# Seven PSUM banks for the half steps, and group scores from pair sums on GpSimd, in a Mamba and mixture-of-experts kernel

### Which function is being tuned?

```python
scores = sigmoid(x @ gate_w.T)                    # 64 experts
scores_for_choice = scores + gate_bias[None, :]
grp = scores_for_choice.reshape(T, 8, 8)          # 8 groups of 8 experts
group_scores = sum(top_k(grp, 2)[0], axis=-1)     # the two best of each group
gidx = top_k(group_scores, 4)[1]                  # four groups stay
masked = where(group is kept, scores_for_choice, 0)
idx = top_k(masked, 8)[1]                         # eight experts
w = 2.5 * scores[idx] / sum(scores[idx])
out = sum_e w_e * (silu(x @ Wg_e.T) * (x @ Wu_e.T)) @ Wd_e.T + shared expert
```

### What was edited?

From half step 10 on, the bank comes from a ring of seven (0, 1, 5, 3, 6, 4, 7); each step waits for the last step that used its bank, or for the last reader of what was in it. The first three full steps wait for the last half steps of their own banks. For the two best of each group, the tree of maxima and minima on VectorE is replaced: GpSimd adds the bias and forms the sums of all 28 pairs of a group's 8 scores, and VectorE takes the largest of the 28. The routing that is left on VectorE goes between products in one or two pieces per step.

```diff
-NHB = 4
-PIECES = 2
+TWICE = (3, 9, 10)
+HALF_BANK = [(4, 7, 3, 6)[i % 4] for i in range(10)] + [(0, 1, 5, 3, 6, 4, 7)[i % 7] for i in range(14)]
...
+            def tree():
+                pt = pool.tensor_tensor
+                ch = choice.rearrange("p t (g e) -> p (t g) e", g=NG)
+                pool.wait_ge(rows_in, 16)
+                pool.wait_ge(scores_ready, 1)
+                pt(choice, scores, bc(rows[:, ROW_GB:ROW_GB + E], 1, BT), ALU.add).then_inc(tree_link, 1)
+                pool.wait_ge(tree_link, 1)
+                first = 0
+                for apart in range(1, EPG):
+                    n = EPG - apart
+                    ins = pt(pairs[:, :, first:first + n], ch[:, :, 0:n], ch[:, :, apart:EPG], ALU.add)
+                    first += n
+                ins.then_inc(tree_link, 1)
+            tree()
...
-                act.activation(s_t[i % 2][:, 0:L], half_ps[i % NHB][:, 0:L], ACT.Silu).then_inc(half_s, 1)
+                act.activation(s_t[i % 2][:, 0:L], half_ps[i][:, 0:L], ACT.Silu).then_inc(half_s, 1)
...
-                dve.wait_ge(scores_ready, 1)
-                step = routed(tt(choice[:, own, :], scores[:, own, :], bc(rows[:, ROW_GB:ROW_GB + E], 1, BT), ALU.add))
-                yield
-                dve.wait_ge(route_link, step)
-                tt(h1, ch[:, :, 0:4], ch[:, :, 4:8], ALU.max)
-                step = routed(tt(l1, ch[:, :, 0:4], ch[:, :, 4:8], ALU.min))
...
-                step = routed(tt(k3, m3, k3, ALU.max))
-                yield
-                dve.wait_ge(route_link, step)
-                step = routed(tt(g1, h3, k3, ALU.add))
+                dve.wait_ge(tree_link, 2)
+                step = routed(dve.tensor_reduce(g1, pairs, X, ALU.max))
                 yield
...
-            half_hidden(9)
-            take(routing, 4)
-            half_hidden(10)
-            take(routing, 2)
-            half_hidden(11)
+            half_hiddens(9, SPLIT)
...
-                take(routing, PIECES)
+                take(routing, (e > 0) + (e in TWICE))
...
+            def last_half(i, banks=None):
+                banks = banks or (HALF_BANK[i],)
+                return max([k for k in range(min(i, HALVES)) if HALF_BANK[k] in banks], default=-1)
...
-                if i >= NHB:
-                    pe.wait_ge(half_a, i - NHB + 1)
+                if last_half(i) >= 0:
+                    pe.wait_ge(half_a, last_half(i) + 1)
+                elif HALF_BANK[i] == 1:
+                    pe.wait_ge(x2_kept, S)
+                elif HALF_BANK[i] == 5:
+                    pe.wait_ge(x3lo_ready, S)
...
-                        pe.wait_ge(half_a, (HALVES - 4, HALVES - 3, HALVES)[f])
+                        pe.wait_ge(half_a, last_half(HALVES, ((5, 0), (1, 4), (7, 6))[f]) + 1)
```

More of the change, by code:

```diff
@@ L183, in bidirectional_mamba_moe @@
         g8_t, grepl = cut(BT, NG), cut(BT, NG)
-        t1h, t1l = cut(BT * NG, 4), cut(BT * NG, 4)
-        t2h, t2a, t2l, t2b = (cut(BT * NG, 2) for _ in range(4))
-        t3h, t3a, t3b, gs = (cut(BT * NG, 1) for _ in range(4))
+        pairs, gs = cut(BT * NG, EPG * (EPG - 1) // 2), cut(BT * NG, 1)
         m8, den = cut(BT, 8), cut(BT)
@@ L208, in bidirectional_mamba_moe @@
         x3_ps, logit_ps, rw_ps, x2_ps = (bank[2][:, L:2 * L], bank[5][:, 0:L]), bank[2], bank[2], bank[2]
-        half_ps = (bank[4], bank[7], bank[3], bank[6])
+        half_ps = [bank[b] for b in HALF_BANK]
         gate_ps, up_ps, down_ps = (bank[5], bank[1], bank[7]), (bank[0], bank[4], bank[6]), bank[3]
@@ L242, in bidirectional_mamba_moe @@
             sem(n) for n in ("logits_ready", "scores_ready", "route_link", "rw_ready", "rwT_ready"))
+        tree_link = sem("tree_link")
         gate_ready, up_ready, s_ready, a_ready, h_ready, hhi_ready, lop_ready, lov_ready, down_done = (
@@ L720, in half_hidden @@
                 s = i // SPLIT
-                dve.tensor_tensor(a_t[i % SPLIT][:, s * L:s * L + L], half_ps[i % NHB][:, L:2 * L], s_t[i % 2][:, 0:L], ALU.mult).then_inc(half_a, 1)
+                dve.tensor_tensor(a_t[i % SPLIT][:, s * L:s * L + L], half_ps[i][:, L:2 * L], s_t[i % 2][:, 0:L], ALU.mult).then_inc(half_a, 1)
             def half_hiddens(a, b):
@@ L761, in route @@
                 ch = choice[:, own, :].rearrange("p t (g e) -> p (t g) e", g=NG)
[L762 to L765, removed]
-                dve.wait_ge(scores_ready, 1)
-                step = routed(tt(choice[:, own, :], scores[:, own, :], bc(rows[:, ROW_GB:ROW_GB + E], 1, BT), ALU.add))
-                yield
-                dve.wait_ge(route_link, step)
-                tt(h1, ch[:, :, 0:4], ch[:, :, 4:8], ALU.max)
-                step = routed(tt(l1, ch[:, :, 0:4], ch[:, :, 4:8], ALU.min))
-                yield
-                dve.wait_ge(route_link, step)
[L776 to L788, removed]
-                step = routed(tt(k3, m3, k3, ALU.max))
-                yield
-                dve.wait_ge(route_link, step)
-                step = routed(tt(g1, h3, k3, ALU.add))
+                g1 = gs.rearrange("p n o -> p (n o)")
+                g2 = g1.rearrange("p (t g) -> p t g", t=BT)
+                dve.wait_ge(tree_link, 2)
+                step = routed(dve.tensor_reduce(g1, pairs, X, ALU.max))
                 yield
@@ L1136, in half_step @@
                 elif i > 0:
-                    pe.wait_ge(l_ready, (0, D + 1, 0, U)[i])
+                    pe.wait_ge(l_ready, (0, D + 1, 0, U)[min(i, 3)])
                 own = slice(s * L, s * L + L)
                 for kind in range(2):
-                    ins = three(half_ps[i % NHB][:, kind * L:kind * L + L], w_of(kind, p), x3_hi[:, own], x3_lo[:, own], True, True)
+                    ins = three(half_ps[i][:, kind * L:kind * L + L], w_of(kind, p), x3_hi[:, own], x3_lo[:, own], True, True)
                 ins.then_inc(half_ready, 1)
```

### Where does the old version spend its time?

The page is one execution under the profiler, slowest core; times in us unless marked ns, Lnnn a source line. Parts: engine busy times, 40 slices in busy tenths (PEclk is TensorE's granted clock), DMA queues, the critical chain, the costliest instruction groups (busy, mean ns, idle before and its releaser), DMA issues.

```text
span 145.4 us, 2589 instructions; the slowest of 8 cores (143.5 to 145.4 us)
## 1 busy us (share of the span) xinstructions
PE 136.7 (94%) x719; PEld 113.0 (78%) x719; DVE 121.6 (84%) x286; ACT 96.9 (67%) x201; POOL 92.4 (64%) x131
## 2 busy tenths in 40 slices
PE   5989989999998989899999999999999999999991
PEld 4657868789888878788888888888888888888850
DVE  3574878768759499956999999999999999999962
ACT  0457785378368874485978787768877787766530
POOL 4479174735876700056738999897879878885340
PEclk9999999999999999999888999999999999999998
DMA  5789603300743330003303333331233000000002
GB/s 79 227 191 190 254 1 116 110 0 0 197 132 108 108 108 5 0 0 110 108 0 106 111 115 108 108 108 21 89 113 108 0 0 0 0 7 0 2 0 72
DMA packets 5392, 11.32 MB, mean 78 GB/s; under 512 B 834, under 2 KB 1858, under 8 KB 5378
## 3 DMA queue, kind: packets, MB, share of 16 engines
q1 hardware_dynamic: 4592, 10.36, 24.8%
q10 hardware_dynamic: 786, 0.79, 1.7%
HBM read 10.89 MB, written 0.26 MB: 77 GB/s over the span
## 4 chain that ended last, share of the span: by engine, by line
PE 78%; DVE 12%; ACT 3%; issue 3%; POOL 1%; POOLq 1%; DVEq 0%
PE bank L969 19%; PE bank L971 18%; PE bank L970 18%; PE bank L933 4%; PE bank L979 3%; PE bank L980 3%; DVE arena L721 3%; PE bank L1045 1%; PE bank L1068 1%; PE bank L1011 1%; PE bank L1047 1%; PE bank L1059 1%; ACT L528 1%; ACT L466 1%; PE bank L957 1%
## 5 line engine op out<-in xcount | busy, mean ns | idle before, releaser
L365 POOL TENSOR_TENSOR w_lo<-w_stage,w_hi 128x384 fp32r<-128x384 f32 x46 | 47.2, 1036 | 32.1 <-ACT w_hi L438 32.1
L969 PE MATMUL bank<-x_hi,w_hi 128*128 128x512 f32 (+1 forms) x116 | 41.7, 359 | 1.4 <-DVE arena L721 1.4
L971 PE MATMUL bank<-x_lo,w_hi 128*128 128x512 f32 (+1 forms) x116 | 40.4, 348 | 0.0
L970 PE MATMUL bank<-x_hi,w_lo 128*128 128x512 f32 (+1 forms) x116 | 40.3, 348 | 0.0
L571 ACT ACTIVATE h_hi<-arena 128x512 fp32r<-128x512 f32 x46 | 28.6, 632 | 13.0 <-DVE arena L918 8.5
L410 POOL TENSOR_TENSOR h_lo<-arena,h_hi 128x208 fp32r<-128x208 f32 x46 | 31.4, 696 | 7.4 <-ACT h_hi L571 6.4
L897 DVE TENSOR_TENSOR h_lo<-arena,h_hi 128x304 fp32r<-128x304 f32 x46 | 29.1, 655 | 0.3 <-ACT h_hi L571 0.3
L918 DVE TENSOR_TENSOR arena<-arena,bank 128x512 f32<-128x512 f32 x44 | 28.7, 674 | 0.0
L969 PEld LDWEIGHTS bank<-x_hi,w_hi 128*128 128x128 f32 x116 | 22.1, 191 | 5.2 <-DVE arena L721 2.0
L852 DVE TENSOR_TENSOR arena<-bank,arena 128x512 f32<-128x512 f32 x34 | 23.1, 679 | 2.4 <-PE bank L971 2.4
L971 PEld LDWEIGHTS bank<-x_lo,w_hi 128*128 128x128 f32 x116 | 22.1, 190 | 2.8
(11 more groups left out here) (160 smaller groups left out, 170.7 us busy)
## 6 DMA issues: line engine op xcount, KB each, us to landing
w_stage<-in_wall SPq DMA_DIRECT2D x23, 384.0 KB, 3.2
arena<-in_wc SPq DMA_DIRECT2D x2, 256.0 KB, 5.6
arena<-in_wc SPq DMA_DIRECT2D x1, 384.0 KB, 8.0
arena<-in_wc ACTq DMA_DIRECT2D x1, 256.0 KB, 6.3
arena<-in_x SPq DMA_DIRECT2D x1, 128.0 KB, 2.3
arena<-in_x ACTq DMA_DIRECT2D x1, 128.0 KB, 2.8
arena<-in_wc ACTq DMA_DIRECT2D x1, 128.0 KB, 5.1
arena<-in_mo ACTq DMA_DIRECT2D x1, 128.0 KB, 8.1
```

Of the source, the lines that this page charges most:

```text
L365: pool.tensor_tensor(w_lo[:, at], staged(i), w_hi[:, at].bitcast(F32), ALU.subtract).then_inc(wlo_ready, 1)
L969: pe.matmul(o, wk[0], hi, start=first, stop=False)
L970: pe.matmul(o, wk[1], hi, start=False, stop=False)
L971: return pe.matmul(o, wk[0], lo, start=False, stop=final)
```

### How fast was the old version?

| | |
|---|---|
| median of 3 runs | 146.38 us (146.29 to 146.68) |
| profiled execution | 147.21 us; span of its slowest core 145.4 us |
| busy in the span | PE 94%, VectorE 84%, ScalarE 67%, GpSimd 64% |
| 47 to 52 us | PE 4.59, VectorE 2.94, ScalarE 4.44, GpSimd 3.14 us of 5 |
| 52 to 57 us | PE 4.43, VectorE 4.83, ScalarE 2.45, GpSimd 0.00 us of 5 |
| 57 to 62 us | PE 4.16, VectorE 4.63, ScalarE 2.65, GpSimd 0.00 us of 5 |
| 90 to 110 us | PE 20.00, VectorE 20.00, ScalarE 15.91, GpSimd 17.19 us of 20 |

### Faster or slower?

The edit saved 1.1% of the run time.

The changed kernel takes 144.77 us (144.60 to 144.96, 4 runs) against 146.36 us, a ratio of 0.9888 with a 95% interval of 0.9869 to 0.9907: 1.6 us faster, just below the range that was given. On another chip the same kernel took 145.42 us against 147.22 us, ratio 0.9875 (0.9852 to 0.9898).

A forecast was written before the change was run, and what follows sets the result against it. TensorE was taken to be held by buffers in the half steps, then by VectorE's products at the first full steps. The fourth full step about 0.6 us earlier gave 146.38 - 0.6 = 145.8 us, range 144.9 to 146.7.

The forecast's parts named there:

- That TensorE is held by buffers there, and that the ring ends these waits: Half steps on TensorE: four banks leave about 1.9 us of holes; seven banks remove the waits up to about step 21.
- That VectorE's queue sets the first full steps: From 52.3 us VectorE has fourteen products of about 0.39 us and 6 us of routing, so first full steps still wait.
- That the last product is what to count: End of VectorE's half-step work: the last product ends near 64.2 us, against 63.3 before; fourth full step about 0.6 us earlier.
- The price of an operation in a packed queue: VectorE's products from 52.3 us on: each of the fourteen was counted at about 0.39 us.
- That the full steps would wait for the 20th, 23rd and 24th product: First full steps on TensorE: they still wait for these products, though the first starts near 60.7 us, 1.5 us earlier.
- That the lead then reaches the end whole: After the fourth full step TensorE is always busy, so all of the 0.6 us lead should reach the kernel's end.
- That most of the comparison tree was free: The tree's about 2.5 us of VectorE mostly ran during ScalarE's table loads; a reduction of about 1.0 us replaces it.
- The way to the other side: GpSimd's sums take 5.5 us rather than 3.8, products and routing weights come 1.5 us later: 147.0 us; slower 0.18.

### Why the prediction had the right side and too small a gain

Here a product is VectorE's product of one half step, and products are counted from 0 to 23. Times are taken from TensorE's first matmul on the second sequence's logits, and the stretch is the time from there to its fourth full step.

The main cause of the measured 1.6 us is the order of VectorE's queue. Before, VectorE worked off two pieces of routing after each product from half step 12 on until the routing was done, so the products that free PSUM banks stood behind routing whose result was ready at 60.31 us and first used by TensorE at 64.99. The change lets one piece stand between two products, in three places two. With that alone, in the kernel before, product 16 ended after 7.99 us in place of 10.04, the stretch took 16.67 us in place of 18.27, and the kernel took 144.77 us against 146.47. That is the whole gain of the stretch that the full change has (16.7 us). With the ring and the pair sums kept and only the pieces made dense again, the whole gain was gone: the stretch took 18.27 us where the clock stayed at 1.00.

- **That TensorE is held by buffers there, and that the ring ends these waits.** Right: its three waits of 1.4 us became one of 0.3 us. But the ring was taken for the source of the gain. By itself, in the kernel before, it moved the holes into one wait of 1.15 us ahead of the first full step and was worth 0.85 us of the stretch. Taken out of the full change it cost under 0.1 us (16.78 against 16.7). With the new order and the old tree it was worth 0.7 us (15.98 against 16.67).
- **That VectorE's queue sets the first full steps.** The queue does set them, but its size was wrong, and this is the step that failed. The forecast had fourteen products of 0.39 us and 6 us of routing from 52.3 us on, so a last product 0.9 us later than before, and a fourth full step only 0.6 us earlier, where 1.6 us were measured. Measured, the fourteen products and the routing took 10.45 us (52.03 to 62.48) and not 11.9. The last product ended after 14.27 us against 14.74 before: 0.5 us earlier, and 1.4 us earlier than forecast. The largest part of these 1.4 us is the price of a product: 0.41 us is how long one lasts, but the next operation starts 0.33 us after it. Fourteen at 0.33 are 4.6 us where 5.5 were counted. The routing, with 0.35 us of waits taken off, was 5.5 us where 6 were counted. The forecast's own two terms add up to 11.5 us, a last product at 63.8 and not at 64.2, so 0.4 us of it had no source. Together these are 1.8 us too much, against 0.35 us of waits that the forecast didn't have.
- **That the last product is what to count.** Wrong as well. No full step waited for it in the changed kernel. The last wait was the second full step's, for product 22, which ended after 13.27 us against 14.02 before; the fourth full step follows it by 3.4 us. Before, the full steps were late because of products much further ahead: half step 20 waited for product 16.
- **The price of an operation in a packed queue.** In the changed kernel each of four operations of 256 elements in a row was followed by the next start 0.33 us later. The Trainium skill, Vector Engine (DVE) Microarchitecture Reference, section 5.2, gives 1.0417 ns per column and about 75 ns per instruction once the queue overlaps. For 256 elements that is an estimate of 0.34 us. The trace agrees, with 0.33 us from start to start.
- **That the full steps would wait for the 20th, 23rd and 24th product (19, 22 and 23 counted from 0).** The first wait was about 0.2 us, the second 0.30 us by the profile, and the third didn't come.
- **That the lead then reaches the end whole.** Right. With the clock at 1.00 in both, the last matmul starts after 92.7 us before and after 91.1 us with the change. On cores where the clock stood at 0.81 for 15 us it is 93.6 and 92.0 us. It is 1.6 us both times, as much as the gain of the stretch.
- **That most of the comparison tree was free.** Right, and more so than was said. It ran while ScalarE loaded its tables; with it gone, VectorE sat idle for 3.15 us there, and got a reduction of 1.09 us where it was busiest. With the ring and the new order but the old tree on VectorE, the stretch is 15.98 us against 16.7 of the full change: moving the tree to GpSimd costs 0.7 us there. On four banks, where TensorE still waits 0.5 us for a bank, it costs 0.1 us (16.78 against 16.67).
- **The way to the other side: that GpSimd's sums come too late and VectorE stands still behind them.** It didn't come about. The bias and the seven sums took 3.5 us in all (0.64 and 2.79), and VectorE waited 0.17 us for them.

The prediction listed the new order of the pieces nowhere as a cause, although it is in the diff. VectorE's work entered the sum as a total up to the last product; what decides the start of the full steps is the part of it that stands ahead of each product.

### What carries over to other kernels?

When an in-order engine serves a critical chain and a background job, first count what stands ahead of each link of the chain, and spread the background job as late as its deadline allows; here two lines of order alone gained as much as the full change, which also has seven banks and a second engine, and the order with the seven banks gained most (144.23 us). Moving work to an idle engine gains nothing when the work already ran in its old engine's idle time, and what comes in its place (here a reduction over 896 elements) may fall where the engine is full. For a queue that is packed, price an operation by the distance between starts, not by its duration.

### What did the runs show of the hardware that was not expected?

- **A short idle stretch can halve TensorE's clock.** When the changed kernel's first full steps were held until the last product, TensorE sat idle for 2.95 us on all eight cores, and on six of them the granted clock was then 0.50 (1.2 GHz) for 3 to 7 us; a matmul took 0.43 us instead of 0.23. With the routing pieces made dense (two per step again) the idle time was 2.15 us on all eight, and the clock fell to 0.50 on four. Holding cost 5 us: 2.35 are the hole itself (core 1, where the clock didn't fall to 0.50), and most of the rest is this, as the stretch took 21.76 us on core 5, the slowest, against 19.02 on core 1. Why it comes to some cores and not to others after the same idle time is open. The Trainium skill, TensorE: Matmul & The Clock Gate, Part 1, describes a clock that passes half of the pulses when the engine has been idle; the level agrees. In the changed kernel TensorE's longest wait from 36 to 66 us is 0.5 us, and no 0.50 is seen there.
- **A fall to 0.81 comes to pairs of cores, with the change and without.** In the second profile of the kernel before, the windows' rows of core 0, on the first die, and of cores 4 and 6, both on the second (busy time of PE, PEld, DVE, ACT and POOL, then the granted clock, DMA share and GB/s):

```profile
76.00:80.00 4.00, 4.00 (x17) 3.34 (x16) 4.00 (x7) 2.65 (x5) 3.58 (x5) 0.81 0.32 98
...
76.00:80.00 4.00, 4.00 (x18) 3.22 (x18) 4.00 (x8) 3.40 (x8) 4.00 (x6) 1.00 0.37 108
...
72.00:76.00 4.00, 4.00 (x17) 3.31 (x16) 4.00 (x8) 3.60 (x7) 1.93 (x3) 0.83 0.00 0
```

  At 0.81 nine matmuls take 2.36 us instead of 2.04. On the second die cores 6 and 7 had the fall for 5.0 us and cores 4 and 5 not at all. When the kernel before was given the ring of seven alone, cores 2 and 3 had it for 4.6 us, cores 6 and 7 for 15.2 us, and the other four not at all. The Trainium skill, TensorE: Matmul & The Clock Gate, Part 1, tells of a peak-current limiter that takes a whole die to 13/16 of the clock, which is 0.81, and holds it while the load lasts. The level agrees. The reach doesn't, as it was pairs of cores here, and mostly the length doesn't either: in all profiles but one the clock was back at 1.00 after 4 to 15 us with the matmuls as dense as before; in the changed kernel with dense pieces it stayed at 0.81 to the end on two pairs. What sets its length is open; filling TensorE's holes didn't end it.
- **Half of what that fall takes is given back at the end.** In the kernel before, a fall of 15 us costs 1.9 us from the fourth full step to the 36th matmul before the end (67.4 against 65.5), but the last 36 then take 7.9 us and not 8.9. So the net cost is 0.9 us. At full clock TensorE's weight loads wait 0.6 us near the end for GpSimd's low parts; after the fall this wait isn't there. That accounts for 0.6 of the 1.0 us that is given back; the rest is not shown.
